# Extra TensorE products in the passages between the three stages of a decoder layer

## The edit

A helper issues n products of 128x128 bf16 weights by 512 columns into a PSUM bank. It is called at five places, with waits for the statistics and the inverse root (attention's end) and for the statistics of the first quarter (third block) between calls.

```diff
             for t in range(TB):
                 output(GROUPS - 1, t, t)
-
+            keep_busy(te, keep, ST[0], 16)
+            pe.wait_ge(s_mv2, BATCH * TB)
+            keep_busy(te, keep, ST[0], 8)
+            pe.wait_ge(s_rs2, BATCH)
+            keep_busy(te, keep, ST[0], 12)
+
+def keep_busy(te, keep, bank, n):
+
+    for _ in range(n):
+        te.matmul(bank[:, :], keep.upper[:, :], keep.upper[:, :].unsqueeze(1).to_broadcast([P, 4, P]), start=True, stop=True)
...
             ex.start(pe)
+            keep_busy(nc.tensor, keep, ex.TA, 45)
             ex.T(pe, 0, 0)
             ex.T(pe, 0, 1)
...
             ex.T2(pe, PAIRS, 0)
             ex.Y(pe, PAIRS, 0, expert(LAST))
+            keep_busy(nc.tensor, keep, ex.TX[1], 16)
...
             ex.start(pe)
             pe.wait_ge(keep.s_wc, 16 * LOADS_EARLY)
+            keep_busy(te, keep, lps, 24)
+            pe.wait_ge(s_mv, TB)
+            keep_busy(te, keep, lps, 10)
             transpose_quarter(0)
             first_products(0)
```

## What the kernel has to compute

```python
def _layernorm(x): ...                       # (x - mean) / sqrt(var + 1e-5)
x = x + attention(_layernorm(x), Wqa, Wqb, Wkva, Wkvb, Wo)      # 4 x 512 tokens of 512, 16 heads, causal
x = x + experts_by_token_id(_layernorm(x), token_ids, ctx)      # each token: 1 of 4 experts
x = x + top2_of_8_experts(_layernorm(x), gate, w1, w2, w3) + shared_expert(...)
```

## Where the time went without the edit

| what | before |
|---|---|
| median of three runs (lowest, highest) | 1109.02 us (1104.52, 1109.18) |
| the profiled execution: its own time, its span | 1103.95 us, 1102.2 us |
| TensorE busy, share of the span | 961.8 us, 87% |
| mean granted clock of TensorE | 0.945 |
| granted clock 540 to 555 us, 555 to 560, 560 to 565 | 0.50, 0.50, 0.84 |
| granted clock 690 to 695 us, 695 to 710, 710 to 715, 715 to 725 | 0.56, 0.50, 0.55, 1.00 |
| start to start of two 512-column products at 1.00, at 0.50 | 0.23 us, 0.43 us |
| VectorE ends the second norm's last statistics | 536.93 us |
| VectorE ends the third norm's first statistics, and that quarter's scaling | 702.46 us, 705.82 us |
| GpSimd ends the inverse root of the next quarter | 720.27 us |

### Profiler output for the unedited kernel

The page is one execution under the profiler, slowest core; times in us unless marked ns, Lnnn a source line. Parts: engine busy times, 40 slices in busy tenths (PEclk is TensorE's granted clock), DMA queues, the critical chain, the costliest instruction groups (busy, mean ns, idle before and its releaser), DMA issues. The chain is left out here.

```text
span 1102.2 us, 14495 instructions
## 1 busy us (share of the span) xinstructions
PE 961.8 (87%) x3938; PEld 515.1 (47%) x3939; DVE 476.7 (43%) x1250; ACT 314.2 (29%) x596; POOL 377.0 (34%) x353
## 2 busy tenths in 40 slices
PE   4798998899898998999279998399888999999993
PEld 2344454455445553454168887134333444444441
DVE  4556565766767664674722332463552000000000
ACT  1033232323333332333323332133111232332321
POOL 2543344455644363448400000430352223233231
PEclk9798999999999998999679999599998999999997
DMA  7732444334522254553023332352574454554542
GB/s 295 168 85 65 81 87 62 68 71 90 129 59 62 54 128 88 116 144 110 35 95 133 120 129 90 92 166 96 185 268 169 103 95 88 100 87 95 91 80 38
DMA packets 50813, 118.93 MB, mean 108 GB/s; under 512 B 6160, under 2 KB 6160, under 8 KB 48976
## 3 DMA queue, kind: packets, MB, share of 16 engines
q1 hardware_dynamic: 28336, 63.97, 24.8%
q0 software_dynamic: 11216, 29.76, 12.2%
q10 hardware_dynamic: 11216, 24.65, 6.1%
HBM read 47.18 MB, written 50.07 MB: 88 GB/s over the span
## 5 line engine op out<-in xcount | busy, mean ns | idle before, releaser
L784 PE MATMUL scoresT<-QT,KT 97*128 97x128 f32 (+3 forms) x512 | 170.5, 441 | 16.8 <-DMA QT<-negs 14.3
L603 ACT ACTIVATE PT<-scoresT 128x512 f32<-128x512 f32 (+1 forms) x176 | 98.1, 559 | 181.5 <-PE scoresT L786 171.4
L1198 PE MATMUL c_H<-w,c_xT 128*128 x312 | 143.6, 603 | 0.9 <-issue 0.2
L457 DVE CUSTOM_DVE_ANT_0 maxima<-maxima,masked 128x128 f32<-128x128 f32 (+3 forms) x256 | 121.4, 506 | 51.1 <-PE maxima L761 49.4
L1253 DVE TENSOR_TENSOR c_a<-c_H,c_sil 128x256 f32<-128x256 f32 x51 | 21.6, 424 | 224.4 <-ACT c_sil L1234 224.4
L784 PEld LDWEIGHTS scoresT<-QT,KT 97*128 97x128 f32 x512 | 86.2, 192 | 57.1 <-issue 30.4
L1198 PE MATMUL c_Y<-w,c_aT 128*128 (+1 forms) x204 | 96.2, 594 | 1.8 <-ACT c_aT L1240 0.9
L761 PE MATMUL maxima<-KT,QT 96*128 96x128 f32 (+3 forms) x256 | 90.2, 406 | 1.6 <-DVE negmax L457 1.3
L1198 PEld LDWEIGHTS c_H<-w,c_xT 128*128 128x128 f32 x312 | 56.1, 189 | 62.5 <-issue 61.5
L270 POOL TENSOR_TENSOR rot<-rot 128x512 f32<-128x512 f32 x16 | 20.3, 1270 | 167.6 <-DVE rot L438 167.6
L1624 POOL DMA_INDIRECT out<-c_y,tokens_cur x39 | 61.3, 1572 | 39.0 <-POOL tokens_cur L1620 32.6
(11 more groups left out here) (229 smaller groups left out, 1601.2 us busy)
## 6 DMA issues: line engine op xcount, KB each, us to landing
xn<-xs_c SPq DMA_DIRECT2D x39, 288.0 KB, 3.4
xs_c<-pad ACTq DMA_DIRECT2D x36, 288.0 KB, 2.5
QT<-rot SPq DMA_DIRECT2D x32, 256.0 KB, 5.0
w<-in_w SPq DMA_DIRECT2D x8, 1024.0 KB, 5.6
xn<-xs_b SPq DMA_DIRECT2D x19, 256.0 KB, 2.6
ys_b<-xn ACTq DMA_DIRECT2D x19, 256.0 KB, 2.1
xs_b<-pad ACTq DMA_DIRECT2D x18, 256.0 KB, 2.6
w<-in_w SPq DMA_DIRECT2D x9, 512.0 KB, 3.5
```

Source lines behind the costliest of these rows:

```text
L457: last = v.tensor_tensor_reduce(out=part, in0=part, in1=masked[:, SEQ - w:], scale=1.0, scalar=LOWEST, op0=ALU.add, op1=ALU.max, accum_out ...
L603: a.activation(PT[j][:, heads[0]:heads[-1] + 1, :], ST[i % 2][:, 0:len(heads) * w].rearrange("p (h q) -> p h q", q=w), ACT.Exp).then_inc(s ...
L784: te.matmul(ps[:, x * w:(x + 1) * w], KT[0:QROW + 1, slot, j * P:(j + 1) * P], QT[0:QROW + 1, slot, j * P:], start=(x == 0), stop=False)
L1198: last = self.nc.tensor.matmul(out, l, r, start=(c == 0 and n == 0), stop=(c == chunks - 1 and n == len(terms) - 1))
```

## Measured

The edit hardly moved the run time (+0.44%).

The changed kernel takes 1112.53 us (median of 9 runs, 1109.60 to 1115.43); the kernel before takes 1107.18 us (9 runs, 1104.43 to 1112.43). The ratio is 1.0044 with a 95% interval of 1.0023 to 1.0064: 4.9 us more, between 2.5 and 7.1. The profiled execution took 1113.40 us. TensorE is busier and its mean granted clock higher, 0.958 instead of 0.945, and the kernel is slower. The seven calls of the helper, in four places, added 131 products (4069 against 3938).

The account below looks back on a forecast made before the run. The first passage's path was taken to wait 20.22 us for rows from DRAM, not to run through TensorE. Passages of +0.4 and +0.5 us, about +1 us in 1109, gave 1109.5 us, 8 times in 10 between 1104 and 1113.

Parts of the forecast that it names:

- the second passage: Second block's end into the third block: the meeting moves by about 0.5 us, other effects are absorbed; net +0.5 us.
- both are absorbed: Third block's first quarter: products ending up to 1 us late and up to 2 us saved cost nothing, as TensorE waits until 722.41.
- the first passage: Attention's end into the second block: meeting about 1.4 us later, about 1 us of low-clock cost returned; net +0.4 us.
- The meetings of the engines: TensorE's added products delay the meetings at attention's end by about 1.4 us and the second block's end by about 0.5 us.
- The low clock behind the rows: Second block's start: full clock would save about 2.5 us on transposes and first twelve products; only about 1 us counted.
- the prediction's strongest way to a faster kernel: Clock stays 1.00 over the rows' arrival: 2.5 us saved there, up to 2 us in third block; near 1105; faster 0.16.

## Looking back

### Why the prediction was right in its range and wrong in where the time goes

Forecast were 1109.5 us, about 1 us more than before, and a change of less than 0.5%. Measured are 1112.53 us, a ratio of 1.0044 (1.0023 to 1.0064). The range, 1104 to 1113 us, held it by 0.5 us, and the ratio lies within 0.5% though its interval reaches beyond. Some of that is luck: the forecast started from 1109.02 us, the median of three runs, and nine runs of the kernel before gave 1107.18. The difference was forecast at 0.9 us; the traces place 3.5.

**The main cause.** The products added in the third block make TensorE do the first quarter of the tokens at full clock, so it finishes that quarter early and then waits longer for the second, which GpSimd and VectorE prepare without it. The wait grows from 2.11 to 4.81 us, the granted clock falls to 0.50, and the second quarter starts at half clock: its first eight transposes take 1.97 us instead of 1.09, and the stretch up to GpSimd's fourth inverse root is 2.09 us longer, with TensorE now the engine that the others wait for. Shown twice: with the third block's products alone the third block up to that root took 50.3 us instead of 47.4 (ratio 1.0037), and with the whole change and 18 more unread products in that very gap it took 47.6 us instead of 49.7 (ratio 1.0006).

**The step that failed** was the last one of the second passage: the ten added products behind the statistics end late and the higher clock shortens the shared expert's first product, but "both are absorbed", at a cost of nothing, because TensorE stands still until the second quarter is ready anyway. Both were as said: the first quarter's transposes began 0.9 us behind its last scaling instead of 0.15, and the shared product took 3.70 us instead of 5.46. The wait does absorb them. But the absorbed time is a longer standstill, and behind it the clock was at 0.50; instead of nothing, the third block behind its meeting lost 2.3 us. The prediction had used this very effect in the first passage, from products at half clock behind a gap of 3.56 us, and did not apply it to the gap that the change itself would widen. The Trainium skill, "TensorE: Matmul & The Clock Gate", under "HAM oscillation — how this bites in real kernels", describes a related pattern, a DMA wait between short groups of products after which each group starts cold. Here the wait is for VectorE's scaling, and the trace agrees with its 0.50 behind 4.81 us.

**The meetings of the engines.** Right in kind. TensorE came late to both, since it still had unread products to execute: +1.82 us at attention's end where 1.4 was said, +0.57 us at the second block's end where 0.5 was said. The prediction's own figures for the first, 541.9 less 540.37, give 1.5 and not 1.4. The rest is two small things: the 36 products took 7.94 us instead of the 7.7 or so of the estimate, and TensorE's last real product stood 0.14 us nearer to VectorE's scaling than in the first trace of the kernel before (4.42 us ahead of it instead of 4.56). The rate was right at about 0.22 us a product: one of the 36 takes 0.38 us, and (7.94 - 0.38) / 35 is 0.216 from start to start. The Trainium skill, "TensorE: Matmul & The Clock Gate", under "Wait — 56ns, not 53.3ns?", gives 215.7 ns from start to start for 512 columns at full clock, and the trace agrees.

**The low clock behind the rows.** Behind the wait for the rows that come back from DRAM, the low clock cost some 2.5 us before the change. The prediction counted back 1 us of that, since the added products would end some 4 us before the rows arrive. They ended 2.89 us before, and 1.55 us came back (1.66 against a second trace that was taken of the unchanged kernel). The size was near by luck, for the place was not the one meant: nothing came back at the first tile, whose twelve products still ran at half clock, and it was the second tile that ran at full clock. The clock did not fall in the standstill either; it fell some 1.3 us after the rows had come. With the products stretched until the rows came (58 instead of 45) the first tile gained 2.5 us and the second gave 1.6 back, so keeping the clock up over the rows' arrival, the prediction's strongest way to a faster kernel, did not give its 2.5 us even when its condition was met. The 1105 us named for that way also left out the two late meetings: 1109 less 4.5 plus 1.9 is 1106.4.

**Net.** First passage +0.6 us (said: +0.4), second meeting +0.6 (said: +0.5), third block behind it +2.3 (said: 0): 3.5 us. Against the second trace of the unchanged kernel the first passage is only +0.3 us. The difference to the measured 4.9 us is inside the interval. The 9.4 us between the first two profiled spans overstate the change: 3.5 of them are the routed tiles at the end, a stretch that was 3.8 us longer in the second trace of the unchanged kernel than in its first, and 2.1 more arose inside attention, ahead of the change.

### What to carry to other kernels

Filling an idle engine to keep its clock up is only worth something if the clock is low when the critical work starts, and if the filling also covers the gap that the faster work opens behind it; here covering the first wait alone moved the slow stretch to the next one, which was critical, and none of the five variants with added products was shown faster than the kernel before. Filling ahead of a point where all engines meet costs what it lasts beyond the other engines' work: 24 products at attention's end moved nothing (2.21 us from the scaling to the cast), 36 moved the meeting by 1.8 us. When a change is worth less than half a per cent, compare distances between the same instructions in two traces of each kernel, not the spans.

### What the runs showed of the hardware

- The clock does not follow the length of the last standstill alone. In front of the second quarter TensorE worked at full clock after gaps of 1.02, 2.03, 2.11 and 2.52 us and at half clock after 4.32, 4.81, 5.63 and 5.86 us. But in the second block, with the same 1.49 us of waiting for the first tile's activations, most of the following products ran at 0.63 us each in the kernel before and with 58 products, and all at 0.39 us each in the changed kernel.
- The clock can fall after work has begun again. Behind 2.89 us without work the changed kernel's eight transposes still ran at 1.00, and the products 0.8 us behind them at 0.50.
- One stretch can repeat far better than another in the same kernel. From the second silu to the third block it was 121.91 to 121.94 us in five traces, while the scattered additions, the same instructions each time, spanned between 228.9 and 233.6 us. The runs do not show why.
